# Latent attention: the scores of a pair in tiles 6 and 7 in two steps of half the keys, with the order planned anew

**Trace summary.** How to read it: one execution, slowest core, us unless ns; L and a number is a source line. 1 busy time by engine, 2 the same in 40 slices (tenths; PEclk the granted TensorE clock), 3 DMA queues, 4 the chain that set the end, 5 groups by cost and what they waited for, 6 DMA issues and landing times. The chain is left out here.

```text
span 2374.4 us, 44883 instructions
## 1 busy us (share of the span) xinstructions
PE 2068.5 (87%) x15232; PEld 1616.4 (68%) x15232; DVE 1713.8 (72%) x3132; ACT 1307.7 (55%) x3178; POOL 1435.8 (60%) x1209
## 2 busy tenths in 40 slices
PE   6579999999899899999998789798889978888875
PEld 4467777777677677777776566576667756676654
DVE  5587776777767887677774378787777777878773
ACT  2356666766566566765673464545544555455541
POOL 2465666656665666556662167766767676758673
PEclk7789999999999999999999789999989999999988
DMA  8343333333333433333323137776768676867685
GB/s 270 97 100 87 91 94 91 79 90 89 95 79 90 113 94 86 75 91 85 91 72 95 43 90 179 181 179 153 179 158 196 148 182 168 204 146 188 163 192 121
DMA packets 191583, 298.16 MB, mean 126 GB/s; under 512 B 52265, under 2 KB 97661, under 8 KB 190333
## 3 DMA queue, kind: packets, MB, share of 16 engines
q1 hardware_dynamic: 179068, 271.17, 45.4%
q10 hardware_dynamic: 12288, 24.13, 4.2%
HBM read 56.04 MB, written 20.97 MB: 32 GB/s over the span
## 5 line engine op out<-in xcount | busy, mean ns | idle before, releaser
L1966 POOL TENSOR_TENSOR g_pt<-g_pt,g_rl 128x1024 f32<-128x1024 f32 (+2 forms) x112 | 293.2, 2625 | 123.3 <-DVE g_rl L1902 119.2
L1689 PE MATMUL ps<-g_turned,g_latV 128*64 128x256 f32 (+1 forms) x1984 | 303.0, 451 | 64.7 <-issue 47.3
L851 ACT ACTIVATE l_pp<-ps,l_mx 128x256 f32<-128x256 f32 (+1 forms) x512 | 228.4, 463 | 167.9 <-DVE l_mx L988 167.8
L1790 ACT ACTIVATE g_pt<-ps,g_mx 128x256 f32<-128x256 f32 (+3 forms) x256 | 200.9, 796 | 166.9 <-DVE g_mx L1884 79.8
L1966 POOL TENSOR_TENSOR g_pp<-g_pp,g_rl 128x768 f32<-128x768 f32 (+3 forms) x112 | 238.4, 2137 | 83.6 <-DVE g_rl L1902 83.3
L1127 POOL TENSOR_TENSOR l_pp<-l_pp,l_rl 128x1024 f32<-128x1024 f32 (+1 forms) x128 | 229.7, 1795 | 87.4 <-DVE l_rl L996 87.4
L1790 ACT ACTIVATE g_pp<-ps,g_mx 128x128 f32<-128x128 f32 (+3 forms) x256 | 173.3, 690 | 166.6 <-DVE g_mx L1884 69.9
L1689 PEld LDWEIGHTS ps<-g_turned,g_latV 128*64 128x64 f32 x1984 | 147.2, 147 | 153.8 <-issue 88.0
L1665 PE MATMUL ps<-g_lat_hi,g_q_hi 64*128 64x256 f32 (+3 forms) x896 | 182.1, 394 | 73.5 <-ACT g_pp L1790 33.4
L1914 DVE STREAM_TRANSPOSE g_bt<-g_pt 128x1024 f32<-128x1024 f32 (+1 forms) x176 | 194.2, 1127 | 67.8 <-DMA g_turned<-g_bt 47.7
L1144 POOL TENSOR_TENSOR l_act_lo<-l_u,l_act_hi 114x512 fp32r<-114x512 f32 x96 | 125.4, 1307 | 158.1 <-ACT l_act_hi L901 157.9
(11 more groups left out here) (191 smaller groups left out, 6023.8 us busy)
## 6 DMA issues: line engine op xcount, KB each, us to landing
l_pt<-l_bt SPq DMA_DIRECT2D x1024, 64.0 KB, 2.0
g_turned<-g_bt SPq DMA_DIRECT2D x320, 128.0 KB, 3.1
g_turned<-g_bt SPq DMA_DIRECT2D x320, 96.0 KB, 2.4
g_turned<-g_bt SPq DMA_DIRECT2D x224, 112.0 KB, 2.8
g_turned<-g_bt SPq DMA_DIRECT2D x224, 80.0 KB, 2.1
l_tab<-turns SPq DMA_DIRECT2D x64, 128.0 KB, 2.1
g_turned<-g_bt ACTq DMA_DIRECT2D x64, 128.0 KB, 3.9
g_turned<-g_bt SPq DMA_DIRECT2D x96, 64.0 KB, 2.0
```

What stands on the lines that cost most here:

```text
L851: act.activation(PP[:, i % NP, at, 0:n], ps[:, bank + a, jj * 2 * P:jj * 2 * P + n], ACT.Exp, bias=mx[:, g % 2, h, at:at + 1], scale=-1.0, ...
L1689: last = pe.matmul(o, latV[:, b % 2, c, :], turned[:, :, a, c, :, :], start=(c == 0), stop=(c == t), skip_group_check=True)
L1790: act.activation(probs(k, a), scored(k, a)[0], ACT.Exp, bias=mx[:, u % 2, at:at + 1], accum_out=sm[:, u % 2, at:at + 1]).then_inc(s["ex"], 1)
L1966: pool.tensor_tensor(view, view, rl[:, u % 2, mine(k):mine(k) + n].unsqueeze(2).to_broadcast([P, n, keys(u)]), ALU.mult).then_inc(s["scale ...
```

**Old kernel.**

- time, median of 3 runs: 2378.74 us (2377.64 to 2388.44)
- profiled execution: 2376.21 us, span 2374.4 us
- mean granted clock of TensorE: 0.933 of full speed
- busy in the span: TensorE, VectorE, ScalarE, GpSimd: 2068.5, 1713.8, 1307.7, 1435.8 us
- latent attention, 1395 to 2374 us of the span: 979 us
- TensorE idle before score matmuls, ended by an exponential (all tiles): 33.4 + 30.4 us
- TensorE idle before weighing, "issue": 47.3 us

**Reference program.**

```python
q_blhd = jnp.einsum('bld,dhk->blhk', x_bld, Wq)
latent_bll = jnp.einsum('bld,dc->blc', x_bld, Wkv_down)
k_blhd = jnp.einsum('blc,chk->blhk', latent_bll, Wk_up)
v_blhd = jnp.einsum('blc,chk->blhk', latent_bll, Wv_up)
attn = jnp.einsum('bqhd,bkhd->bhqk', q_blhd, k_blhd) / sqrt(HD)
attn = jax.nn.softmax(jnp.where(mask, attn, neg_inf), axis=-1)   # causal
y_blhd = jnp.einsum('bhqk,bkhd->bqhd', attn, v_blhd)
return jnp.einsum('bqhd,hdo->bqo', y_blhd, Wout)
...
x = x + s * g
```

**Modification.** In tiles 6 and 7 the scores of a pair become two steps. Each step claims two banks, one for each head, and makes half of the keys (448 or 512) of both heads there. Which half of the keys a bank holds follows from its number: of the two banks of a head the lower holds the first half. The first step is placed with a look at whether neighbours of its banks will be free for the second; a head's two banks are adjacent. Maxima and exponentials of a head read both banks in one instruction with one more dimension. `COST` and `RANK` have new values, so the plan orders all steps of the latent attention anew, those of the other tiles as well. Left out below: two imports, and three places in `needs` where a step that waited for `("scores", k)` now waits for the last of `steps(k)`.

```diff
@@ -1176,16 +1179,16 @@
 
     LONG = NT // 2
     ASIDE = (((0, 0), (1, 1), (2, 2), (3, 3)),) * LONG + (((0, 0), (1, 1)),) * (NT - LONG)
-    COST = (3.389, 3.692, 2.362, 2.773, 4.055, 3.841, 3.584, 5.63)
+    COST = (3.471, 3.519, 2.419, 3.062, 4.333, 5.048, 2.885, 5.766)
     RANK = {
-        "pe": {"latent": -37.37, "values": -24.23, "query": -21.49, "scores": -24.42, "weigh": 9.75, "wout": 26.71,
-              "back": 23.25},
-        "act": {"split_x": -24.31, "latent": -47.07, "values": -25.31, "query": -14, "exp": 0.79, "evacuate": 15.28,
-              "gate": 0, "move": 6},
-        "dve": {"latent": -2.15, "query": -27.3, "largest": 8.76, "share": 2, "blocks": 23.87, "gate": 24.02,
-              "back": 10.87},
-        "pool": {"split_x": -30, "scale": 2.48, "divide": 10.98},
-        "sp": {"xn": -28.83, "f": 20, "x": 17.94, "move": 5.73, "store": 43.03},
+        "pe": {"latent": -47.88, "values": -29.05, "query": -34.61, "scores": -24.34, "weigh": 9.15, "wout": 44.86,
+              "back": 30.91},
+        "act": {"split_x": -31.25, "latent": -45.22, "values": -28.31, "query": -23.3, "exp": -3.37,
+              "evacuate": 4.64, "gate": 1.21, "move": 0.23},
+        "dve": {"latent": -16.34, "query": -43.2, "largest": 9.59, "share": -14.23, "blocks": 21.4, "gate": 24.02,
+              "back": 1.84},
+        "pool": {"split_x": -30.64, "scale": -27.92, "divide": 13.5},
+        "sp": {"xn": -28.83, "f": 20.74, "x": 17.94, "move": -3.85, "store": 40.5},
     }
     READERS = {"latent": ("dve", "latent"), "values": ("act", "values"), "query": ("dve", "query"),
                "weigh": ("act", "evacuate"), "wout": ("dve", "gate"), "back": ("dve", "back")}
@@ -1219,7 +1222,7 @@
         heads = [(k, a) for k in range(K) for a in range(self.heads[k + 1] - self.heads[k])]
         apart = [(k, a) for k, a in heads if a == 0 or self.apart(k)]
         some = [(k, a) for k, a in heads if a == 0 or self.long(k)]
-        events = {"scores": [("scores", k) for k in range(K)], "share": [("share", k) for k in range(K)],
+        events = {"scores": [e for k in range(K) for e in self.steps(k)], "share": [("share", k) for k in range(K)],
                   "exp": [("exp", k, a) for k, a in heads], "scale": [("scale", k) for k in range(K)],
                   "largest": [("largest", k, a) for k, a in apart], "blocks": [("blocks", k, a) for k, a in some],
                   "weigh": [("weigh", u, i) for u in range(U) for i in range(2 if self.units[u][1] else 1)],
@@ -1235,6 +1238,13 @@
                        for engine, kinds in self.RANK.items()}
         self.arrange()
 
+    def steps(self, k):
+        return [("scores", k, 0), ("scores", k, 1)] if self.apart(k) else [("scores", k)]
+
+    def halves(self, k, a):
+
+        return tuple(self.bank["scores", k, i][a] for i in range(2))
+
     def wide(self, t):
         return 4 if t < 2 else 2
 
@@ -1278,6 +1288,8 @@
             w, heads = (t + 1) * P, self.wide(t)
             if kind == "scores":
                 parts = [256] * 3 if t in (4, 5) else [min(w - c, CH) for c in range(0, w, CH)]
+                if len(event) > 2:
+                    return 0.15 + 3 * (w / 2 / 2400 + 0.018) + 0.09 * event[2]
                 return 0.1 + heads / 2 * (0.18 + sum(3 * (c / 2400 + (0.018 if c > P else 0.056)) for c in parts))
             return {"share": 0.12, "exp": 0.235 + 0.00084 * w, "scale": 0.06 + 0.00183 * w * heads}.get(
                 kind, 0.08 + 0.00104 * w * (1 if (self.apart(n) if kind == "largest" else self.long(n)) else heads))
@@ -1309,10 +1321,12 @@
             last = self.first[u - 1] - 1 if lead else None
             tail = lambda kind, k: (kind, k, 1 if self.long(k) else 0)
             end = lambda k: ("exp", k, self.wide(self.units[self.pairs[k][0]][1]) - 1)
-            if kind == "scores":
+            if kind == "scores" and len(event) > 2 and event[2]:
+                out += [("pe", ("scores", n, 0))]
+            elif kind == "scores":
                 out += [("dve", ("query",) + divmod(self.query_of(u, p), GP // 2)), ("dve", ("latent", z))]
             elif kind == "largest":
-                out += [("pe", ("scores", n))]
+                out += [("pe", self.steps(n)[-1])]
                 if lead and event[2] == 0:
                     out += [("act", end(last))]
             elif kind == "exp":
@@ -1456,17 +1470,27 @@
             return (min(some, key=lambda i: (max(now, free[i]), -i)),) if some else None
         t = self.units[self.pairs[event[1]][0]][1]
         if t < 6:
-            n = 2 if t < 4 else 3
+            n, later = 2 if t < 4 else 3, {}
             runs = [tuple(range(i, i + n)) for i in range(8 - n)]
         else:
-            runs = [(i, i + 1, j, j + 1) for i in range(6) for j in range(i + 2, 6)]
+            runs, later = self.choices(event, free, now)
         runs = [r for r in runs if late(r) is not None]
         if not runs:
             return None
-        best = min(runs, key=lambda r: (late(r), r))
-        if t >= 6 and max(free[i] for i in best[:2]) > max(free[i] for i in best[2:]):
-            best = best[2:] + best[:2]
-        return best
+        return min(runs, key=lambda r: (late(r) + self.WAIT * later.get(r, 0.0), r))
+
+    WAIT, HELD = 0.5, 3.0
+
+    def choices(self, event, free, now):
+
+        beside = lambda i: [j for j in (i - 1, i + 1) if 0 <= j < 7]
+        if event[2]:
+            a, b = self.bank[event[:2] + (0,)]
+            return [(i, j) for i in beside(a) for j in beside(b) if i != j and i != b and j != a], {}
+        when = lambda i: max(0.0, free[i] - now) if free[i] is not None else self.HELD
+        later = {(i, j): min((max(when(x), when(y)) for x in beside(i) for y in beside(j) if len({i, j, x, y}) == 4), default=None)
+                 for i, j in itertools.permutations(range(7), 2)}
+        return [r for r in later if later[r] is not None], later
 
     def claim(self, event, banks, free, holder, until):
 
@@ -1479,7 +1503,7 @@
         for i, bank in enumerate(banks):
             if kind == "scores":
                 heads = self.heads[n + 1] - self.heads[n]
-                reader = ("act", ("exp", n, (0 if i < len(banks) // 2 else 1) if self.apart(n) else heads - 1))
+                reader = ("act", ("exp", n, i if self.apart(n) else heads - 1))
             else:
                 engine, name = self.READERS[kind]
                 reader = (engine, (name, n) + (event[2:] if kind == "query" else ()))
@@ -1550,10 +1574,15 @@
 
             banks, n = plan.bank["scores", k], keys(pairs[k][0])
             if plan.long(k):
-                at = banks[2 * a] * CH if len(banks) == 4 else banks[0] * CH + a * n
+                at = banks[0] * CH + a * n
             else:
                 at = banks[a % 2] * CH + a // 2 * n
             return flat[:, at:at + n], at
+
+        def both(k, a):
+
+            low, high = sorted(plan.halves(k, a))
+            return ps[:, low:high + 1:high - low, 0:keys(pairs[k][0]) // 2]
 
         def parts(k, a):
 
@@ -1674,6 +1703,32 @@
                                                  cut[rows, i, 64 * i:P], start=False, stop=(i == 1), skip_group_check=True)
                     last.then_inc(s["sc"], 1)
 
+                def half(k, i):
+
+                    u, p = pairs[k]
+                    b, t, r = units[u]
+                    z, tok = tile(u)
+                    at, n = plan.query_of(u, p), keys(u)
+                    if i == 0:
+                        pe.wait_ge(s["qlo"], at + 1)
+                        pe.wait_ge(s["latlo"], z + 1)
+                    banks = [plan.halves(k, a)[i] for a in range(2)]
+                    upper = [banks[a] == max(plan.halves(k, a)) for a in range(2)]
+                    for m, (q_, l_) in enumerate(((qh, lath), (qh, latl), (ql, lath))):
+                        for a in range(2):
+                            rows, c = slice(64 * a, 64 * a + 64), n // 2 if upper[a] else 0
+                            last = pe.matmul(ps[:, banks[a], 0:n // 2], q_[rows, at % QS, p % 2, tok],
+                                             l_[rows, b % 2, c:c + n // 2], start=(m == 0), stop=(m == 2 and not upper[a]),
+                                             skip_group_check=True)
+                    for m in range(2):
+                        for a in range(2):
+                            if upper[a]:
+                                rows = slice(64 * a, 64 * a + 64)
+                                last = pe.matmul(ps[:, banks[a], n // 2 - P + 64 * m:n // 2], eye[rows, m, :],
+                                                 cut[rows, m, 64 * m:P], start=False, stop=(m == 1), skip_group_check=True)
+                    if i == 1:
+                        last.then_inc(s["sc"], 1)
+
                 def weigh(u, i, bank):
 
                     b, t, r = units[u]
@@ -1719,6 +1774,8 @@
                         values(e[1], plan.bank[e])
                     elif e[0] == "query":
```

(17 more changed lines are left out.)

**After the run.** Change in run time: -0.78%.

| | before | changed |
|---|---|---|
| time, median of 10 runs | 2377.44 us (2365.97 to 2388.44) | 2357.73 us (2346.39 to 2363.82) |
| ratio | 1 | 0.9922, 95% interval 0.9905 to 0.9939 |
| profiled execution | 2376.21 us | 2346.39 us |
| mean granted clock of TensorE, profiled execution | 0.933 | 0.944 |

0.78% of 2377.44 us are 18.5 us. The profiled execution of the changed kernel was the fastest of its ten, so the two traces differ by more, 29.8 us. Of that, 4.6 us lie ahead of the latent attention, in instructions that the change doesn't touch: its first VectorE instruction starts at 1351.38 us before and at 1346.80 us after. Another 2.3 us lie between that instruction and the first row maxima. (The 979 us given for the latent attention ahead of the prediction left out its first 44 us.)

A forecast was written before the change was run, and what follows sets the result against it. In the latent attention neither TensorE nor VectorE was full; VectorE was nearest a limit in tiles 6 and 7, TensorE waiting for banks. 18 us gained less 3 us given back made 15 us net, 2364 us, range 2338 to 2388 us.

The forecast's parts named there:

- its main term: Tiles 3, 6 and 7: some thirty TensorE waits for an exponential, 0.77 us saved in each, about 23 us.
- The total: Whole kernel: 18 us gained, 3 us given back, 15 us net, 2364 us.
- the saving that it was added up from: Latent attention: 18 us gained, as VectorE waits less for scores, before 3 us of cost.
- TensorE's wait for banks: Score matmuls of tiles 3, 6 and 7: 48.4 us idle before them, 42.8 us of it ended by an exponential.
- The step that failed: VectorE gains perhaps 18 of its 29 us of waiting for scores; its 44.0 us idle before the longest transposes stays.
- Masks that no longer run in pairs: Added mask matmuls on TensorE: perhaps 0.1 us a pair, 6 us, half of it felt.
- the reads of two banks are free: Maxima and exponentials that read two blocks in one instruction were taken to cost nothing extra.
- The new order: It touches every tile, which makes the forecast uncertain both ways; no size given.
- The loss that it could bring: Tiles 6 and 7: weighing waits 0.6 us more in each of 64 pairs, some 40 us, 2404 us; slower 0.21.

**Why the time was forecast about right, and its main term wrong.**

The main cause is the order planned anew, of all engines together: with the split alone, in the old order, the time stayed. Split and order were taken apart as far as the runs go:

| ratio to the kernel before | one claim of four banks | two claims of two banks, one half directly behind the other | two claims, other work between the halves |
|---|---|---|---|
| old order | 1 | 1.0008 (0.9992 to 1.0025) | not run |
| new order | not run | 0.9945 (0.9922 to 0.9968) | 0.9922 (0.9905 to 0.9939) |

In the middle column the first half may start as soon as two banks are free, in both rows; what differs is the order, and it is worth 0.6%, some 15 us. Part of what the order does is to have those banks free: by the plan the first half waits for no exponential of the pair just before in 28 of 64 pairs in the old order and in 61 in the new. That TensorE does other work between the halves adds 5 us that are not clear of the noise. Since the left cell of the new order is empty, the gain is shown to need the new order; whether it needs the two claims beside it is not shown.

- **The total.** Forecast were 15 us net, 2364 us; measured 18.5 us, a median of 2357.73 us. The direction, the size and the range held. That the total came so close is luck: the saving that it was added up from did not show where it was put, and the gain came from the new order, to which the sum gave nothing.
- **Which engine waits, and for what.** The forecast took TensorE's wait for banks as the thing that the change shortens: some thirty waits for an exponential, of which the first half of the scores fills 0.77 us each, about 23 us. Six of the thirty belong to tile 3, which the change does not split; tiles 6 and 7 had 24, with 40.3 us. With the split alone, in the old order, the first half did run ahead of 14 such waits (by that price 11 us, an estimate), and the waits in these tiles fell by 8.5 us to 31.8. The mechanism is real, at under half of its size, and the time stayed, at 1.0008. In the new order these waits were 27.2 us, and 27.5 us with the halves put together.
- **The step that failed** is the one to the time: that VectorE, nearest to its limit, would gain 18 of its 29 us of waiting for scores, while its waits before the transposes stay. It was the other way round. The wait of the maxima of tiles 6 and 7 for scores went from 28.9 to 31.5 us, the transposes' wait for the moving DMAs from 61.2 to 34.9 us (all idle time before them from 92.0 to 71.5). And the run with the split in the old order shows what the forecast saving is worth by itself: the wait of these maxima fell to 21.2 us and the time stayed, with more waiting before the transposes (97.5 us) and before the maxima of the other tiles (32.8 against 25.9 us).
- **The terms of cost.** Masks that no longer run in pairs were put at 6 us of TensorE, half of it felt. In tiles 6 and 7 the trace has TensorE busy with masks for 22.4 us before and 32.3 after, and with scores and masks together for 123.1 and 126.0 us. So some 3 us show, at a higher granted clock. That the reads of two banks are free was right: the maxima took 1209 and 1214 ns, the exponentials of 1024 keys 1114 and 1113 ns.
- **The new order** was named as an uncertainty both ways and given no term, though it was the main one. The loss that it could bring was put at 2404 us, by more waiting before weighing. Two other kernels took that time: the new planning values with the four-bank step 2403.87 us, the split with the old values 2405.62 us. The mechanism fits in part at most: in the first of them the waits before weighing that nothing in the profile ends rose from 47.3 to 59.0 us, but TensorE's waits for exponentials ahead of scores rose more, from 65.1 to 86.6 us. Both runs say that the values belong to the steps that they were found for.
- **What stays open.** No part of the new order could be shown to be the one that pays. GpSimd's wait for the evacuations that its divisions need fell with the gain (93.9 to 53.8 us), but GpSimd's new order alone, in the kernel before, made that wait 109.9 us and the time 2407.74 us; its old order in the changed kernel took 2426.06 us. With four engines near the new order and TensorE in the old one the kernel took 2751.1 us. The granted clock is a rival that no run takes out: it was 0.941 against 0.934, and among runs of the kernel before such a difference goes with some 7 us.

The Trainium skill says in "Trainium Architecture — The Big Picture", section "Inside one NeuronCore", that each engine has its own instruction stream and that they synchronize only through semaphores. The trace agrees as far as it goes: with the first half of the scores made to wait for four banks at its new place, a wait of 3.47 us stands ahead of the weighing that follows it in TensorE's stream, and the kernel took 2522.41 us.

The halves have 448 or 512 columns. The Trainium skill gives 512 fp32 columns as the most that one matmul may write, one bank, in "PSUM — Partial Sum Buffer", section "The four PSUM rules"; the widest score matmul in this trace has 512.

**What to carry to other kernels.**

Where several engines work through one chain in fixed orders, a wait that is shortened on one of them is worth nothing until the next link is looked at: with the split alone 7.7 us of waiting for scores went, more waiting stood before other steps, and the time stayed. When a change brings a step of its own and a new plan, price the plan as a term, from the plan's own end if it has one, and test the two apart by holding the order fixed; planning values taken over from one to the other cost 1%. Before a run is read as taking something away, look in its trace whether it is gone: with the halves put together the early start was still there, in 14 waits. A step that waits for less may be put ahead of other work; if it is put there and waits for as much as before, everything behind it pays.

**What the runs showed of the hardware.**

The layers ahead of the latent attention have the same instructions in all of these kernels, and yet the first VectorE instruction of the latent attention started between 1346.80 and 1360.65 us in the profiled executions, at granted clocks of 0.94 to 0.95 on average up to there. That is 14 us, nearly the size of the whole result, so two single traces are compared from the start of the part that differs, and the gain is taken from the medians.
